# Attention scores and row maxima in 64-row tiles of TensorE, issued in head pairs

**Trace summary.** One profiled execution on the slowest core, in us unless ns is written; L12 is line 12 of the kernel. 1 busy time (PEld: TensorE's weight loads), 2 busy tenths in 40 slices (PEclk: granted clock), 3 DMA queues, 4 the chain that ended last, 5 costly groups with the idle time before them and its releaser, 6 DMA issues.

```text
span 726.7 us, 13234 instructions
## 1 busy us (share of the span) xinstructions
PE 649.8 (89%) x3580; PEld 305.4 (42%) x3581; DVE 497.5 (68%) x875; ACT 414.8 (57%) x845; POOL 260.2 (36%) x405
## 2 busy tenths in 40 slices
PE   4468999999979999999899999599999999999894
PEld 2223332433323243333233323122488888888622
DVE  8967678778747867878998777367544444444375
ACT  1002776786746777677576677377644444444491
POOL 6331005105100610510436665773043444444440
PEclk9855999999989999999999999799999999999997
DMA  6451052150323225122024124210112212112193
GB/s 170 141 174 63 2 99 87 65 121 24 98 90 64 87 84 101 60 82 64 2 95 142 48 89 134 65 53 28 27 56 59 58 58 58 58 55 59 34 246 102
DMA packets 62852, 58.13 MB, mean 80 GB/s; under 512 B 6108, under 2 KB 58844, under 8 KB 61260
## 3 DMA queue, kind: packets, MB, share of 16 engines
q1 hardware_dynamic: 58488, 48.72, 24.1%
q0 software_dynamic: 4320, 8.89, 3.7%
HBM read 28.88 MB, written 28.32 MB: 79 GB/s over the span
## 4 chain that ended last, share of the span: by engine, by line
PE 68%; DVE 14%; POOL 6%; issue 6%; DMA 4%; ACT 2%; DVEq 0%; SPq 0%; ACTq 0%; POOLq 0%
PE ps L544 12%; PE ps L582 12%; PE ps L615 12%; PE ps L556 11%; PE ps L636 6%; DVE negm L903 6%; POOL slots L1217 5%; PE ps L496 3%; PE ps L625 3%; DVE x_sb L1048 3%; DMA k_st<-terms 2%; DVE xn L845 1%; PE ps L492 1%; PE ps L468 1%; PE ps L463 1%
## 5 line engine op out<-in xcount | busy, mean ns | idle before, releaser
L903 DVE TENSOR_REDUCE negm<-ps 128x2 f32<-128x1024 f32 x256 | 309.3, 1223 | 108.8 <-PE ps L556 106.8
L708 ACT ACTIVATE probs<-ps 128x512 f32<-128x512 f32 x512 | 297.7, 600 | 145.4 <-PE ps L544 130.2
L544 PE MATMUL ps<-q_st,k_st 102*128 102x512 bf16 x512 | 194.9, 388 | 4.0 <-ACT probs L708 1.4
L556 PE MATMUL ps<-k_st,q_st 96*128 96x512 bf16 x512 | 161.2, 398 | 7.1 <-DVE negm L903 6.6
L582 PE MATMUL ps<-probs,v_st 128*32 128x512 f32 x1024 | 138.1, 612 | 1.5 <-ACT ctx_sb L748 0.9
L544 PEld LDWEIGHTS ps<-q_st,k_st 102*128 102x128 bf16 x512 | 48.9, 97 | 157.2 <-ACT probs L708 108.7
L1239 POOL DMA_INDIRECT results<-v_stage,y_to x71 | 68.2, 961 | 111.2 <-DVE v_stage L1068 108.5
L1159 POOL CAST msplit<-negm 128x16 bf16<-128x16 f32 x32 | 6.9, 215 | 256.0 <-DVE negm L903 256.0
L615 PE MATMUL ps<-w_sb,xn 128*128 x284 | 97.5, 466 | 0.0
L1075 DVE TENSOR_TENSOR parts<-rest,ps 128x352 f32<-128x352 f32 x71 | 37.0, 521 | 79.9 <-PE ps L615 79.1
L770 ACT COPY parts<-ps 128x256 f32<-128x256 f32 x71 | 26.5, 373 | 87.4 <-PE ps L625 87.4
(11 more groups left out here) (154 smaller groups left out, 552.6 us busy)
## 6 DMA issues: line engine op xcount, KB each, us to landing
terms<-parts SPq DMA_DIRECT2D x16, 384.0 KB, 2.6
q_st<-terms SPq DMA_DIRECT2D x16, 384.0 KB
k_st<-terms SPq DMA_DIRECT2D x16, 384.0 KB
slots<-blank SPq DMA_DIRECT2D x12, 387.0 KB, 6.7
xt<-slots SPq DMA_DIRECT2D x71, 64.5 KB, 1.8
terms<-parts SPq DMA_DIRECT2D x16, 256.0 KB, 2.9
w_sb<-in_w SPq DMA_DIRECT2D x16, 176.0 KB
x_sb<-in_x SPq DMA_DIRECT2D x8, 256.0 KB, 4.9
```

The lines of the kernel that those rows point to most:

```text
L544: nc.tensor.matmul(score_bank(b, s, j), k_st[par][0:ROWS + MROWS, place_of(h), kb * P:(kb + 1) * P], q_st[par][0:ROWS + MROWS, h // 2, :], ...
L556: last = nc.tensor.matmul(ps_m[:, qb, :], q_st[mb][0:ROWS, h // 2, qb * P:(qb + 1) * P], k_st[mb][0:ROWS, place_of(h), :], start=True, sto ...
L708: nc.scalar.activation(probs[:, n % 8, :], score_bank(b, s, j), ACT.Exp, scale=float(HD) ** -0.5).then_inc(probs_made, 1)
L903: nc.vector.tensor_reduce(negm[:, g % 2, 2 * half:2 * half + 2, kb], ps_m[:, 2 * half:2 * half + 2, :], axis=AX.X, op=ALU.max, negate=True ...
```

**Timings so far.**

| what | value |
|---|---|
| time, median of 3 runs | 725.54 us (725.32 to 731.26) |
| span of the profiled execution | 726.7 us |
| PE busy | 649.8 us (89%) |
| PEld busy | 305.4 us (42%) |
| DVE (VectorE) busy | 497.5 us (68%) |
| ACT (ScalarE) busy | 414.8 us (57%) |
| POOL (GpSimd) busy | 260.2 us (36%) |
| TensorE and VectorE on the chain that ended last | 68% and 14% |

**Computes.**

```python
xn = _layernorm(x, axis=-1)
x = x + _L0_attn_ref(xn, W_Q, W_K, W_V, W_O) + _L0_ffn_ref(xn, Wg, W1, W2, W3)

# in _L0_attn_ref
q = q * cos + _rotate_half(q) * sin
k = k * cos + _rotate_half(k) * sin
scores = jnp.einsum('bhqd,bhkd->bhqk', q, k) / math.sqrt(HEAD_DIM)
attn = jax.nn.softmax(scores, axis=-1)
ctx = jnp.einsum('bhqk,bhkd->bhqd', attn, v)
```

**Patch.** Each head of a pair has its 48 term rows, and the three rows of its maximum, in its own half of the partitions (rows 0 to 50 and 64 to 114), in q_st and k_st alike. So a score matmul has 51 rows and a maxima matmul 48. k_st needs no zeros and has PAIRS blocks where it had H; y_first, which lay in it, is a buffer of its own. The order on TensorE is score 0, score 1, maxima for the odd and the even head, shared work, score 2, score 3, maxima for both. A maxima pair has the two heads of a pair for one query block, and its semaphore is raised once, by the second matmul. The maxima rows are brought by four DMAs a group, where there were two.

```diff
-ROWS = 2 * TERMS * HD
-MROWS = 2 * 3
+ROWS = TERMS * HD
+MTERMS = 3
+HALF = P // 2
...
+def rows_of(hh, n):
+    return slice(HALF * hh, HALF * hh + n)
...
-        k_st = [sb(f"k_st{i}", [P, H, L], BF16) for i in range(2)]
+        k_st = [sb(f"k_st{i}", [P, PAIRS, L], BF16) for i in range(2)]
...
-        y_first = k_st[0][:].bitcast(F32).rearrange(as_tiles, d=D)
+        y_first = sb("y_first", [P, TILES, D])
...
-                        for pr in range(G // 2):
-                            sp.dma_start(q_st[pb][ROWS:ROWS + MROWS, 2 * (u[3] % GROUPS) + pr, :],
-                                         mrow[MROWS * pr:MROWS * (pr + 1), :]).then_inc(max_rows, 16)
+                        for j in range(G):
+                            first = HALF * (j % 2) + ROWS
+                            sp.dma_start(q_st[pb][first:first + MTERMS, 2 * (u[3] % GROUPS) + j // 2, :],
+                                         mrow[MTERMS * j:MTERMS * (j + 1), :]).then_inc(max_rows, 16)
...
-                    nc.tensor.matmul(score_bank(b, s, j), k_st[par][0:ROWS + MROWS, place_of(h), kb * P:(kb + 1) * P],
-                                     q_st[par][0:ROWS + MROWS, h // 2, :],
+                    own = rows_of(h % 2, ROWS + MTERMS)
+                    nc.tensor.matmul(score_bank(b, s, j), k_st[par][own, h // 2, kb * P:(kb + 1) * P],
+                                     q_st[par][own, h // 2, :],
                                      start=True, stop=True).then_inc(scores_made, 1)
 
-                def maxima(half):
+                def maxima(half, hh):
+
                     if not find:
                         return
-                    h = G * mg + kb
+                    pr, qb = divmod(2 * kb + half, NT)
                     m = 2 * (NT * grp + kb) + half
-                    if m >= 2:
+                    if m >= 2 and hh == 1:
                         pe.wait_ge(max_found, at(m - 1, 2 * STEPS, d))
-                    for qb in (2 * half, 2 * half + 1):
-                        last = nc.tensor.matmul(ps_m[:, qb, :], q_st[mb][0:ROWS, h // 2, qb * P:(qb + 1) * P],
-                                                k_st[mb][0:ROWS, place_of(h), :], start=True, stop=True)
-                    last.then_inc(max_scores, 1)
+                    own = rows_of(hh, ROWS)
+                    last = nc.tensor.matmul(ps_m[:, 2 * half + hh, :],
+                                            q_st[mb][own, 2 * mg + pr, qb * P:(qb + 1) * P],
+                                            k_st[mb][own, 2 * mg + pr, :], start=True, stop=True)
+                    if hh == 0:
+                        last.then_inc(max_scores, 1)
 
                 score(0)
-                maxima(0)
                 score(1)
+                maxima(0, 1)
+                maxima(0, 0)
                 for u in uses(b, s, "A"):
                     shared(b, u, d)
                 score(2)
-                maxima(1)
                 score(3)
+                maxima(1, 1)
+                maxima(1, 0)
...
-            nc.vector.memset(k_st[0][0:ROWS].bitcast(F32), 0.0).then_inc(zeros_made, 1)
...
-                    nc.vector.tensor_reduce(negm[:, g % 2, 2 * half:2 * half + 2, kb],
+                    nc.vector.tensor_reduce(negm[:, g % 2, qb, 2 * pr:2 * pr + 2],
                                             ps_m[:, 2 * half:2 * half + 2, :], axis=AX.X, op=ALU.max,
                                             negate=True).then_inc(max_found, 1)
...
-            nc.gpsimd.memset(k_st[1][0:ROWS].bitcast(F32), 0.0).then_inc(zeros_made, 1)
```

More of the change, by code:

```diff
@@ L97 @@
 CONSTANTS = IDENTITY + 16
-def place_of(h):
-    return h % 2 * PAIRS + h // 2
+def rows_of(hh, n):
+    return slice(HALF * hh, HALF * hh + n)
 ORDER = {}
@@ L113, in at, with block_kernel @@
     return base + slope * d
-def block_kernel(nc, x, w_q, w_k, w_v, w_o, w_g, w1, w2, w3, cos_t, sin_t, own_head, out):
+def block_kernel(nc, x, w_q, w_k, w_v, w_o, w_g, w1, w2, w3, cos_t, sin_t, ones_rows, out):
     with ExitStack() as ctx:
@@ L220, in block_kernel @@
         consts = sem("consts")
-        zeros_made, own_loaded = sem("zeros_made"), sem("own_loaded")
+        ones_loaded = sem("ones_loaded")
         rot_made = sem("rot_made")
@@ L333, in _ @@
             for i in (0, 1):
-                sp.dma_start(k_st[i][ROWS:ROWS + MROWS].bitcast(F32), own_head).then_inc(own_loaded, 16)
+                for hh in (0, 1):
+                    sp.dma_start(k_st[i][HALF * hh + ROWS:HALF * hh + ROWS + MTERMS].bitcast(F32),
+                                 ones_rows).then_inc(ones_loaded, 16)
             def write_parts(b, d):
@@ L353, in load_stacks @@
                     for hh in (0, 1):
-                        rows_ = slice(hh * TERMS * HD, (hh + 1) * TERMS * HD)
-                        dst = q_st[b % 2][rows_] if qk == 0 else k_st[b % 2][rows_, hh * PAIRS:(hh + 1) * PAIRS]
+                        dst = (q_st, k_st)[qk][b % 2][rows_of(hh, ROWS)]
                         sp.dma_start(dst.rearrange("r p l -> r (p l)"), terms[b % 2, qk].rearrange(
@@ L363, in step @@
                 if s == 2 and -1 <= b < B - 1 and b != 0:
-                    if b == -1:
-                        sp.wait_ge(zeros_made, 2)
                     load_stacks(b + 1, d)
@@ L522, in step @@
                 if (b, s) == (0, 0):
-                    pe.wait_ge(own_loaded, 2 * 16)
+                    pe.wait_ge(ones_loaded, 4 * 16)
                     pe.wait_ge(logits_kept, 1)
                 if live and kb == 0:
-                    pe.wait_ge(max_rows, at(32 * (GROUPS * b + g + 1), 32 * GROUPS, d))
+                    pe.wait_ge(max_rows, at(16 * G * (GROUPS * b + g + 1), 16 * G * GROUPS, d))
                 if find and s % (2 * NT) == 0 and mg == 0:
@@ L679, in shared @@
                     if GROUPS * b + rel >= 1:
-                        act.wait_ge(max_rows, at(32 * (GROUPS * b + rel), 32 * GROUPS, d))
+                        act.wait_ge(max_rows, at(16 * G * (GROUPS * b + rel), 16 * G * GROUPS, d))
                     nc.scalar.copy(mrow[:], misc.bitcast(BF16)[0:3 * G, 0:L]).then_inc(misc_emptied, 1)
@@ L1245, in _ @@
             pipeline(pool, step, experts)
-INS = ["x", "w_q", "w_k", "w_v", "w_o", "w_g", "w1", "w2", "w3", "cos_t", "sin_t", "own_head"]
+INS = ["x", "w_q", "w_k", "w_v", "w_o", "w_g", "w1", "w2", "w3", "cos_t", "sin_t", "ones_rows"]
 def kernel(L0_attn_x, L0_attn_W_Q, L0_attn_W_K, L0_attn_W_V, L0_attn_W_O, L0_ffn_Wg, L0_ffn_W1, L0_ffn_W2, L0_ffn_W3):
@@ L1260 @@
                     for f in (np.cos, np.sin))
-    own_head = np.zeros((2, 3, 2, PAIRS, L // 2), np.uint32)
-    own_head[0, :, 0] = own_head[1, :, 1] = 0x3F803F80
-    own_head = own_head.view(np.float32).reshape(MROWS, H, L // 2)
+    ones_rows = np.full((MTERMS, PAIRS, L // 2), 0x3F803F80, np.uint32).view(np.float32)
     def lay(a, *axes):
@@ L1276 @@
                   w1=lay(L0_ffn_W1, 2, 0, 1), w2=lay(L0_ffn_W2, 2, 0, 1), w3=lay(L0_ffn_W3, 2, 0, 1),
-                  cos_t=cos_t, sin_t=sin_t, own_head=own_head)
+                  cos_t=cos_t, sin_t=sin_t, ones_rows=ones_rows)
     nc = bacc.Bacc("TRN2", target_bir_lowering=False, num_devices=1)
```

**Effect.** Slower: a run takes 0.89% more time than it did.

The changed kernel takes 733.62 us (median of 4 runs, 730.81 to 741.53) against 727.53 us before: a ratio of 1.0089, 95% interval 1.005 to 1.0129. It is 0.9% slower. The forecast was 687 us, 5.6% faster.

A forecast was written before the change was run, and what follows sets the result against it. It took TensorE to bound the attention steps, with VectorE not far under; 0.3 to 0.35 us less for 118 steps gives 35 to 41 us, and two removed clears at most 1 us: 687 us, range 662 to 714.

The forecast's parts named there:

- the halves of a pair run together: Attention steps: eight 512-column matmuls use half the rows each; where both halves overlap, four slots go, up to 0.86 us a step.
- The named way to a slower kernel: Attention steps: halves don't overlap, tile-size switches drain the array; 0.3 us more a step, about 761 us; slower by over 1% 0.09.
- the bare ring: Attention step after a second exponential: score, maxima, context product, next pair and two exponentials, about 3.1 to 3.2 us.
- mean step of 3.25 to 3.3 us: Attention steps after the change: the 3.1 to 3.2 us plus pauses from VectorE's bursts (layer norm, rope, routing).
- 0.3 to 0.35 us: Claimed gain for each of 118 attention steps, from 3.6 us to 3.25 to 3.3 us.
- TensorE as the bound: Attention steps: TensorE busy 96.8 and 93.6 us in 100 at full clock, with VectorE not far under it.
- a step with a transpose: Attention step quoted to show TensorE as the bound: score to score 3.28 us without a pause.
- 35 to 41 us: Claimed total gain in the attention steps: 0.3 to 0.35 us less for 118 steps.
- The stretch that was counted too long: Attention steps from the first score at 67 us to the experts at about 490 us: some 118 of 128 steps.

**Why the prediction was wrong.**

**Main cause.** The change halves TensorE's time for scores and maxima, but a bare step (one without shared work) is not bounded by that time. It is bounded by a ring of waits between TensorE and ScalarE, because there are only two score banks: context product (1.0 us), score (0.42 to its result), two exponentials (1.1), last score and maxima (0.65), next context product. It takes 3.09 to 3.15 us at full clock after the change. Before it, with the maxima issued between the scores, the ring took 3.05 to 3.11 us. The halves shorten the ring by about 0.2 us and the pair order lengthens it by 0.27. That is shown by one-part changes: with the pair order on the full array a bare step takes 3.32 to 3.38 us and the kernel 743.4 us; with the halves in the old order 2.88 to 2.94 us and 722.6 us; with both, 3.09 to 3.15 us and 733.6 us. So the gain was all but gone, some 6 us in the other steps. What turned this small gain into a loss, 733.6 against 727.5 us, is TensorE's granted clock, which fell from 0.950 to 0.915 of full speed over the run as TensorE waited more: with one pair of useless matmuls put into its waits the clock rose to 0.933 and the time fell to 725.7 us. That the clock accounts for most of the loss is an estimate (below). The halves in the old order have almost the same granted clock as the changed kernel, 0.917, so the 11 us between these two are not the clock but the order.

**That the halves of a pair run together: right.** A pair of scores takes 0.22 us, as one score did, and TensorE's busy time from 80 to 436 us falls from 337.9 to 304.7 us. The named way to a slower kernel, that the halves don't overlap and changes of tile size cost 0.3 us a step, didn't happen; the kernel got slower all the same.

**That the bare ring takes 3.1 to 3.2 us after the change: right.** It was added up from the kernel before and came out at 3.09 to 3.15 us.

**The step that failed: turning that ring into a mean step of 3.25 to 3.3 us, and taking it from 3.6 us.** 3.6 was a mean over all steps before, those with shared work and waits among them; 0.15 us on top of the bare ring was to cover all of these after the change. Over the same 96 steps the mean is 3.77 us before and 3.83 after. A bare step takes 3.05 to 3.11 us before, so the gain in the ring was not 0.3 to 0.35 us but slightly less than nothing. The prediction took TensorE as the bound since it was busy 97 in 100, and quoted a step with a transpose that ran 3.28 us without a pause. A bare step beside it would have shown 3.1 us, with a pause of about 0.27 us ahead of the third score, for an exponential: the transpose had filled that pause. What really changed in the other steps is small: those with q or k went from 4.83 to 4.50 us, those with the copy of the context, where ScalarE's copy now stands in the ring, from 3.38 to 3.59. The sum of the 16 steps of a batch, each by its median, fell from 58.3 to 57.3 us, some 6 us over 96 steps instead of the 35 to 41 us that the forecast had for 118.

**A cost that the prediction left out: the clock.** Over the same 96 steps the kernel is 5.6 us longer (367.7 against 362.1 us), so some 11.6 us went elsewhere. From 74 to 436 us TensorE's granted clock is at its lower level (1.2 GHz) for 39.0 us, against 6.8 us before. The worst stretch comes behind a pause of 5 us at the loop's edge that both kernels have; before, then after:

```profile
206.00:226.00 20.00, 16.21 (x84) 4.93 (x88) 10.29 (x11) 12.56 (x24) 0.87 (x4) 0.83 0.48 99
```

```profile
206.00:226.00 20.00, 14.46 (x56) 2.90 (x56) 6.75 (x8) 8.22 (x18) 0.87 (x4) 0.57 0.45 88
```

At half clock a bare step takes 4.20 us instead of 3.15, 0.25 us for each us at half clock; 32 us more make 8 of the 11.6. This price is an estimate from the steps. The runs of the changed kernel fit it, without showing which causes which: the slowest, 741.5 us at a granted clock of 0.902, has about 31 us more at half clock than the fastest, 730.8 us at 0.922, and takes 10.7 us longer, 0.34 us for each. The profile is of the fastest, so a median run, at 0.915, loses more to the clock than is worked out here. The link to TensorE's waits is shown: with one pair of maxima issued twice, useless work in a wait, the half-clock time fell to 25.4 us, and the kernel got faster, 725.7 us against 733.6; with the pair issued three times it was 23.0 us at half clock, and 732.9 us, which is not clear of the changed kernel. The Trainium skill (TensorE: Matmul & The Clock Gate, Part 1) says that the default state is throttled and activity releases the throttle. By that rule, the trace agrees: the granted clock from 80 to 436 us is 0.95 with 304.7 us busy, 0.97 with 316.9, 0.98 with 328.0 and 0.99 with 337.9. What stays open is whether busy time or the rows at work counts, and how much of the remaining 3.6 us is the clock too.

**The stretch that was counted too long.** The forecast gave its gain to 118 steps and let the experts begin at about 490 us; the first expert matmul is at 520.9 us before and at 524.0 us after. In the last 22 of these steps GpSimd's sends of rows to the experts' slots are the chain that counts, one each 1.27 us:

```profile
442.90 0.96 POOL slots L1222
...
444.17 0.96 POOL slots L1222
```

From the 97th context product to the first expert matmul it took 84.9 us before and 83.7 after, and no less than 83.7 us in any other kernel read for it (the halves in the old order, with and without the repeated pair, the pair order on the full array, and the changed kernel with its first maxima twice and three times). A faster score there would have been worth next to nothing: 22 of the 118 steps, about 7 of the 35 to 41 us.

**What to carry to other kernels.**

Where TensorE hands banks to ScalarE in turn, look for the ring of waits and write down its terms before counting TensorE's busy time; compare a bare step with a bare step, never with the mean. Two matmuls that can run together are worth issuing together only where both of their banks are free: with two banks, the second of a pair waits for an exponential, and work behind it that needs no bank waits too. Here the halves gave 0.9% in the old order and cost 0.9% in the order that was meant to help them.

**What the chip showed that was not expected.**

TensorE at 84 to 88% busy falls to half clock again and again, for 39 us of 362, where the same kernel at 94 to 97% did so for 7 us and only behind a pause of 5 us. The waits of 0.5 us in each bare step did not do it alone, as long runs of such steps stay at full clock. The falls came behind waits that were longer or closer together, and short all the same: 0.88 us at 87.3 us (below) and at 145.5 us, 0.47 and 0.64 us in one step at 182 us, 0.47 and 0.44 us in one step at 309 us, 1.70 and 0.79 us from 383 us on. Only one fall stands behind a longer wait, the pause of 5 us that both kernels have.

```profile
87.30 0.38 PE L464 MATMUL ps<-ident_bf,msplit 128*12 128x128 bf16 x4 [0.88 <-ACT logits L700]
...
88.75 1.69 PE L589 MATMUL ps<-probs,v_st 128*32 128x512 f32 x8
```

The context product behind that wait takes 1.69 us instead of 1.06. It is no rule: the like wait of 0.88 us at 273.5 us was followed by none, and the kernel before waited 1.47 us at 382.3 us and kept its clock. Making TensorE repeat a matmul pair in its waits made the kernel faster by about 1%.
